# Layer-1 weight scaling and its add transfers one group of tiles earlier, layer-2 adds at every second output tile

### Which function is being tuned?

```python
h = tok(x)                                  # local attention on every second token: 32 x 64 x 192
h = h + attn(layernorm(h))                  # a scan over 64 steps, state W, b per head
h = h + ffn(layernorm(h))
# attn, one step
Z  = k @ W + b
g  = grad_of_layernorm_l2(Z, v - k)
W  = W - e * outer(k, g);  b = b - e * g
out = q + layernorm(q @ W + b)
# ffn: eight experts, two per token
W1 = w_fast1 + m_gate1 * w_slow1 + h_fast1  # per expert, 192 x 768
hid = square(relu(x @ W1 + b1))
W2 = w_fast2 + m_gate2 * w_slow2 + h_fast2  # per expert, 768 x 192
acc = acc + gate * (hid @ W2 + b2)
```

### Which lines change?

The scalings of a pair's six pieces stand one group earlier: those of the first pair among the evictions of the normalized tiles 10 to 15, those of pair g + 1 in group g. The adds of w_fast1 follow: the first pair's is issued ahead of the loop over the tiles, and at the end of groups 0 to 2 the h_fast1 add of that group's pair and the w_fast1 add of the next. Of the nine layer-1 adds that stood in the second to fourth blocks of the scan, the three of the last h_fast1 stand in the last block, at its steps 2, 3 and 4, behind a wait for all 28 adds before them; the other six stand in the preparation. In the output stage the h_fast2 adds stand at tiles 4, 6, 8, 10, 12 and 14 instead of 2 to 9, and two come behind the last tile.

```diff
--- before.py
+++ after.py
@@ -500,6 +500,7 @@
                 for part in range(3):
                     add_w1_part(c, n, part)
 
+            add_w1(0, "w_fast1")
             for i in range(NT):
                 if i == NT // 2:
                     eng.wait_ge(hd_done, 2 * NG)
@@ -511,10 +512,9 @@
                 if i == 0:
                     eng.wait_ge(w_in, 16 * NW)
                 eng.tensor_tensor(qst[:, i % 4, :], qst[:, i % 4, :], btok[:, :], ALU.add).then_inc(qb_out, 1)
-                if i % 4 == 3 and 4 < i < NT - 1:
-                    add_w1(i // 4 - 1, "h_fast1")
                 if i % 4 == 3 and i < NT - 1:
-                    add_w1(i // 4, "w_fast1")
+                    add_w1(i // 4, "h_fast1")
+                    add_w1(i // 4 + 1, "w_fast1")
 
             eng.wait_ge(qv_done, NT)
             for k in range(2):
@@ -551,13 +551,10 @@
                     eng.wait_ge(mnb_in, 16 * H * NG)
                     eng.tensor_tensor(mn[:, 2 * BLK:S, :], mn[:, 2 * BLK:S, :],
                                       eta96[:, 2 * BLK:S].unsqueeze(2).broadcast_to([R, S - 2 * BLK, MW]), ALU.mult).then_inc(mnb_out, 1)
-                if i in (1, 2, 3):
-                    if J == 1:
-                        add_w1_part(2, "h_fast1", i - 1)
-                    if J == 2:
-                        add_w1_part(3, "w_fast1", i - 1)
-                    if J == 3:
-                        add_w1_part(3, "h_fast1", i - 1)
+                if J == NB - 1 and i in (2, 3, 4):
+                    if i == 2:
+                        eng.wait_ge(w_acc, 16 * (21 + E - 1))
+                    add_w1_part(3, "h_fast1", i - 2)
                 if J >= 4 and (i == 1 or i == 3 and J < NB - 1):
                     add_w2(2 * (J - 4) + i // 2, "w_fast2")
 
@@ -577,10 +574,12 @@
                 y_tile(i)
                 if i == 0:
                     add_w2(E - 1, "w_fast2")
-                if i == 2:
+                if i == 4:
                     eng.wait_ge(w_acc, 16 * (24 + E))
-                if 2 <= i < E + 2:
-                    add_w2(i - 2, "h_fast2")
+                if i >= 4 and i % 2 == 0:
+                    add_w2(i // 2 - 2, "h_fast2")
+            for e in (E - 2, E - 1):
+                add_w2(e, "h_fast2")
 
 
             eng.wait_ge(zq_done, NT)
@@ -1165,6 +1164,13 @@
             eng.activation(std0[:, :], mv[:, :, 1], ACT.Sqrt, bias=epsc[:, 0:1]).then_inc(std_out, 1)
             eng.wait_ge(rt_prep, 1)
             eng.activation(emb[:, DR + 1:DR + 2], emb[:, DR:DR + 1], ACT.Sqrt).then_inc(std_out, 1)
+            def scale(w, m):
+                eng.activation(w, w, ACT.Copy, scale=m).then_inc(w_sc, 1)
+
+            def scale_w1(n):
+                e, m = divmod(n, 3)
+                scale(w1[:, e, HH * m:HH * (m + 1)], mg[:, 0, e:e + 1])
+
             def silu(g):
                 cols = slice(512 * g, 512 * (g + 1))
                 eng.wait_ge(hd_done, 2 * g + 2)
@@ -1175,16 +1181,14 @@
                 for i in range(4 * g, 4 * g + 4):
                     eng.wait_ge(xnT_done, i + 1)
                     eng.activation(xnTs[:, i, :, :], bank[i % 2][:, 0:2 * P].rearrange("p (c t) -> p c t", c=2), ACT.Copy).then_inc(xnT_out, 1)
+                    if i == 10:
+                        eng.wait_ge(rt_in, 16 * 17)
+                        eng.wait_ge(w1_in, 16 * 12)
+                    if i >= 10:
+                        scale_w1(i - 10)
                 if g == 1 or g == 2:
                     silu(g - 1)
             EVAC = [2, 3, 4, 5]
-
-            def scale(w, m):
-                eng.activation(w, w, ACT.Copy, scale=m).then_inc(w_sc, 1)
-
-            def scale_w1(n):
-                e, m = divmod(n, 3)
-                scale(w1[:, e, HH * m:HH * (m + 1)], mg[:, 0, e:e + 1])
 
             def scale_w2(n):
                 e, m = divmod(n, 3)
@@ -1209,10 +1213,8 @@
                     if i >= 4:
                         eng.wait_ge(q_st[i % 4], 16 * (i // 4))
                     eng.activation(qst[:, i % 4, :], bank[6 + i % 2][:, 0:D], ACT.Copy).then_inc(qt_out, 1)
-                    if i == 0:
-                        eng.wait_ge(rt_in, 16 * 17)
-                        eng.wait_ge(w1_in, 16 * 12)
-                    scale_w1(6 * g + i % 4)
+                    if g < NG - 1:
+                        scale_w1(6 * (g + 1) + i % 4)
                 far_evac(0, g)
                 if g == NG - 1:
                     eng.wait_ge(prep_mm, 4)
@@ -1226,8 +1228,8 @@
                     eng.activation(kqm[HD:P, row:row + 4, 0, :],
                                    bank[m % 2][0:S, :].rearrange("p (r c t) -> p r c t", c=2, t=S)[:, :, 0, :],
                                    ACT.Copy, scale=-1.0, bias=-1.0).then_inc(km_out, 1)
-                    if m % NGR in (1, 3):
-                        scale_w1(6 * g + 4 + m % NGR // 2)
+                    if g < NG - 1 and m % NGR in (1, 3):
+                        scale_w1(6 * (g + 1) + 4 + m % NGR // 2)
                     if g == NG - 1 and m % 2 == 1:
                         km_rows(eng, g, m % NGR // 2)
                 if g + 2 < NG:
```

### What did one profiled run look like?

How to read it: one execution, slowest core, us unless ns; L and a number is a source line. 1 busy time by engine, 2 the same in 40 slices (tenths; PEclk the granted TensorE clock), 3 DMA queues, 4 the chain that set the end, 5 groups by cost and what they waited for, 6 DMA issues and landing times.

```text
span 669.7 us, 14825 instructions
## 1 busy us (share of the span) xinstructions
PE 544.8 (81%) x4410; PEld 399.2 (60%) x4411; DVE 374.6 (56%) x1449; ACT 343.1 (51%) x1106; POOL 295.6 (44%) x326
## 2 busy tenths in 40 slices
PE   6958999998579787978745988813999999999991
PEld 4833576456245344544333777613889899999981
DVE  5791145244466576677672878777444545555440
ACT  3534235435377687788774667620444445444440
POOL 1030124332347656776523955115265655556541
PEclk9979669977688789898857789956999999999997
DMA  4291059995358447534537994150132323233224
GB/s 137 57 300 56 24 94 132 160 205 79 55 99 164 92 102 159 84 62 61 87 48 173 165 159 102 49 163 24 23 48 49 47 49 52 44 55 47 49 35 112
DMA packets 92687, 61.98 MB, mean 93 GB/s; under 512 B 43618, under 2 KB 88147, under 8 KB 92595
## 3 DMA queue, kind: packets, MB, share of 16 engines
q0 software_dynamic: 24512, 27.83, 26.0%
q1 hardware_dynamic: 65048, 32.57, 20.9%
q10 hardware_dynamic: 3067, 0.87, 0.6%
HBM read 43.94 MB, written 15.70 MB: 89 GB/s over the span
## 4 chain that ended last, share of the span: by engine, by line
PE 50%; DVE 13%; issue 10%; ACT 10%; DMA 8%; POOL 6%; DVEq 1%; SPq 1%; POOLq 0%; ACTq 0%
PE bank L1123 11%; PE bank L1107 7%; PE bank L1112 4%; PE bank L900 4%; ACT Gst L1279 3%; ACT SQJ L1249 3%; PE bank L984 2%; ACT sc L1252 2%; DVE JK L1545 2%; PE bank L889 2%; PE bank L877 2%; DVE M L1553 2%; PE bank L888 2%; DVE Wv_ L1539 2%; PE bank L878 2%
## 5 line engine op out<-in xcount | busy, mean ns | idle before, releaser
L626 POOL DMA_INDIRECT acc_d<-arena,idx x39 | 61.9, 1586 | 81.0 <-DVE arena L1788 74.5
L1123 PE MATMUL bank<-arena 128*128 x468 | 85.3, 332 | 3.8 <-issue 2.4
L1123 PEld LDWEIGHTS bank<-arena 128*128 128x128 f32 x468 | 75.0, 190 | 8.5 <-issue 7.5
L1773 DVE TENSOR_TENSOR arena<-bank,b1c 128x384 f32<-128x384 f32 x78 | 39.8, 552 | 56.4 <-PE bank L1112 56.4
L984 PE MATMUL bank<-PRS,ident 128*96 128x512 f32 (+1 forms) x98 | 58.7, 688 | 14.0 <-POOL PRS L544 12.1
L544 POOL TENSOR_TENSOR PRS<-M,MY 96x512 f32<-96x512 f32 (+1 forms) x56 | 62.0, 1115 | 17.1 <-DVE M L1553 17.1
L1107 PE MATMUL bank<-arena 128*128 128x128 f32 x468 | 60.0, 279 | 1.4 <-DVE arena L1773 0.9
L535 POOL TENSOR_TENSOR PRS<-M,MY 96x384 f32<-96x384 f32 (+5 forms) x48 | 31.7, 661 | 66.0 <-DVE M L1553 64.2
L1107 PEld LDWEIGHTS bank<-arena 128*128 128x128 f32 x468 | 58.4, 195 | 2.0 <-DVE arena L1773 1.1
L1346 ACT ACTIVATE arena<-bank 128x256 f32<-128x256 f32 x39 | 15.0, 384 | 85.8 <-PE bank L1099 85.8
L1357 ACT ACTIVATE arena<-arena 128x384 f32<-128x384 f32 x78 | 36.5, 515 | 31.6 <-PE bank L1123 31.6
(11 more groups left out here) (322 smaller groups left out, 1278.2 us busy)
## 6 DMA issues: line engine op xcount, KB each, us to landing
arena<-in_L_ffn_w_slow SPq DMA_DIRECT2D x8, 576.0 KB, 6.0
arena<-in_L_ffn_w_fast POOLq DMA_DIRECT2D x8, 576.0 KB, 7.7
arena<-in_L_ffn_h_fast POOLq DMA_DIRECT2D x8, 576.0 KB, 7.6
arena<-in_L_ffn_w_slow SPq DMA_DIRECT2D x4, 768.0 KB, 7.6
arena<-in_L_ffn_w_fast POOLq DMA_DIRECT2D x4, 768.0 KB, 8.9
arena<-in_L_ffn_h_fast POOLq DMA_DIRECT2D x4, 768.0 KB, 8.4
arena<-in_L_ffn_w_slow SPq DMA_DIRECT2D x8, 192.0 KB, 8.0
hmix_d<-arena SPq DMA_DIRECT2D x1, 1536.0 KB, 14.4
```

The source lines that it names most:

```text
L626: eng.indirect_dma_start(out=acc_d, out_offset=IndirectOffsetOnAxis(ap=idx[:, s:s + 1], axis=0), in_=YO[s % 4], in_offset=None, compute_op ...
L1123: mm = eng.matmul(bank[7][:, 0:D], HT2[:, P * c:P * (c + 1)], W2[:, ds(e * (KH * D) + D * c, D)], start=c == 0, stop=c == KH - 1)
L1773: eng.tensor_tensor(RL[:, HH * m:HH * (m + 1)].rearrange("p (c n) -> p c n", n=P), bank[m][:, 0:HH].rearrange("p (c n) -> p c n", n=P), b1 ...
```

### How fast was the old version?

| quantity | before |
|---|---|
| time, median of 3 runs | 670.6 us (661.02 to 673.59) |
| profiled execution, its own time | 671.5 us |
| span of that execution's records | 669.7 us |
| TensorE busy / weight loads | 544.8 us / 399.2 us |
| VectorE / ScalarE / GpSimd busy | 374.6 / 343.1 / 295.6 us |
| mean granted TensorE clock | 0.864 |
| preparation / scan / output stage, about | 45 to 177 / 177 to 355 / 355 to 421 us |

### Did it help?

Change in run time: -0.98%.

| | before | after |
|---|---|---|
| time, median of 20 runs each | 668.69 us (661.02 to 675.28) | 661.37 us (654.97 to 670.3) |
| ratio, 95% interval | | 0.9902 (0.9876 to 0.9928) |
| profiled execution, its own time / span | 671.5 / 669.7 us | 660.4 / 658.7 us |
| start of the scan (first PRS product) | 177.06 us | 172.86 us |
| scan, to the first product of `y_tile` | 180.61 us | 178.82 us |

The medians differ by 7.3 us.

A forecast was written before the change was run, and what follows sets the result against it. Bounds: TensorE almost without a gap in preparation, a serial four-engine chain in the scan, waits through GpSimd in the output stage. 5 - 3.5 + 6 - 1.5 = 6 us, from 670.6 to 664.5 us, between 653 and 674.

The forecast's parts named there:

- Output stage, 6 us: Output stage: spreading the h_fast2 adds and putting two behind the last tile gives back 6 us together.
- 0.7 us a tile: Output stage: adds at every second tile save GpSimd 0.7 us per tile, some 5 us, part given back by TensorE.
- the hold of 6.61 us ahead of the last add: Output stage: the last add holds GpSimd 6.61 us ahead of the eleventh tile; most of it should be hidden.
- a wait of 4.33 us for a q load: Output stage: a q load holds GpSimd 4.33 us; with the transfers spread, most of it should be hidden.
- Scan, 5 us against 3.5 us: Scan: nine issues leaving the second to fourth blocks give 5 us; a wait in the last block costs 3.5 us.
- a wait in the last block: Scan's last block: the new parts wait for a layer-2 add to land, making GpSimd's next product late; charged 3.5 us.
- Preparation, plus 1.5 us: Preparation: ScalarE's six scalings among the last normalized tiles' evictions may wait for the weights, costing 1.5 us.
- The strongest way to the other side: Last block's wait costs its whole 7.7 us; TensorE sets the output stage's pace, nothing comes back there: about 675 us.

### Why was the prediction right in size, and where it was wrong?

The prediction was 664.5 us, from 670.6 (its terms add up to 664.6); the time fell from 668.69 to 661.37 us. The main cause is the output stage: with the h_fast2 adds spread over it, and nothing else changed, the kernel took 661.76 us, and the stage fell from 59.44 to 53.72 us. The stage was held by the bytes of the packed adds: they delayed a store that VectorE waited for.

- **Output stage, 6 us: the size was right by luck, the step to it was wrong.** The prediction's step was that GpSimd sets the pace with 3.3 us a tile, 1.4 of it for an issue, so that an issue at every second tile is worth 0.7 us a tile; the hold of 6.61 us ahead of the last add and a wait of 4.33 us for a q load were to be mostly hidden on top. None of the three was the main loss. From the fourth to the ninth tile they came every 3.27 us before and every 3.18 us with the change, 0.1 us less instead of 0.7, and from the seventh on every 3.83 us; the prediction counted ten tiles at 3.3 us, where the trace of before has five such intervals. Issuing at every tile again, in half adds with the same bytes over the same tiles, left the stage at 54.43 us. Moving the held add alone behind the last tile left the stage at 59.35 us and the time at 670.11 us. And the wait for the q load ends before the first of these adds is issued; it was 4.33, 3.05 and 2.80 us in three traces with packed adds, and 2.84 to 3.56 us in five with spread or small ones.
- **What the loss was instead: the transfers.** A sixth of the bytes, with the eight issues where they had been, brought the stage to 53.39 us. From the end of that q load's wait to the last tile it took 48.69, 50.06 and 51.22 us in the three traces with packed adds, and 43.06 to 43.94 us in the five others; 5.4 of the 6.1 us between the profiled executions of before and after lie there. Packed at one add of 576 KB per tile, the adds kept the DMA engines at a share of 1.3, and VectorE, about to write the fourth normalized tile, waited for the store out of the buffer that it writes: 2.22 us before, 3.81 us with the held add moved, 2.10 us with the output stage of the changed kernel put back. In all three the write began within 0.1 us of the landing of the store's second transfer, which came 6.6, 6.0 and 6.2 us after its issue; in the five others it landed in 1.8 to 3.6 us, and there was no such wait. GpSimd's pace had a smaller share: SyncE issues this store behind a q load that waits for GpSimd's eighth tile, 6.0 us after the tile was written before and 4.7 us with the change.
- **What the wait cost.** TensorE ran short of work behind it (busy for 5.20 us before, and 4.17 us with the held add moved, of the 8 us from 386 to 394 us), and its clock over the next 8 us was 0.61 and 0.56, between its levels of 1.2 and 2.4 GHz, against 1.00 in the runs with spread or small adds. From the tenth tile to the last it took 26.69 us before and 22.99 us with the change, 3.7 us for a wait of 2.22 us; how much of the rest the clock took is not measured apart.
- **The queues.** The wait stood at a store that SyncE issues, the bytes came from adds that GpSimd issues. The Trainium skill, "DMA: Bandwidth & Descriptors", section "Issuing engines are not separate DMA queues", states that transfers from any engine run on the same 16 DMA engines and interleave. The runs agree: cutting GpSimd's bytes took VectorE's wait away. On the clock, the Trainium skill, "TensorE: Matmul & The Clock Gate", section "HAM oscillation — how this bites in real kernels", describes waits for DMA after which TensorE goes on at the lower clock. Here TensorE stood behind VectorE's wait for a DMA, and the 0.61 and 0.56 are in line with it.
- **What limits the stage now.** VectorE is busy for 7.5 of 8 us, and a tile takes 3.83 us. TensorE's records cover 7.9 of 8 us too, but the chain of waits runs mostly on VectorE there, with steps of 0.3 us on ScalarE. The prediction had named TensorE as the engine that would take part of the gain back; it was VectorE.
- **Scan, 5 us against 3.5 us: right in kind, and they cancel.** The prediction gave 5 us for the adds that leave the second to fourth of the scan's eight blocks, and charged 3.5 us for a wait in the last block. The second block, from its first product to the next block's, took 24.95, 24.35, 25.45 and 25.85 us in four kernels with the old scan, and 20.15, 22.13, 21.06 and 20.16 us in four with the adds gone: 4.3 us by the means. The last block and the way to the first tile took 27.63 us instead of 23.72, so the wait cost 3.9 us. With the last h_fast1 add back in the fourth block it took 23.74 us, and the kernel 657.07 us. The third and fourth blocks are shorter by 1.8 and 0.5 us by the means, but the first block, which the change leaves alone, varies from 21.93 to 24.86 us, so no gain is shown in them.
- **Preparation, plus 1.5 us: over-sized.** The prediction let ScalarE wait for the weights ahead of its six scalings among the last normalized tiles. It did not wait; from its second silu to its first copy of keys out of PSUM it took 4.91 us instead of 4.40, 0.5 us more.
- **The strongest way to the other side** had the wait in the last block cost 7.7 us and the output stage bring nothing; the wait cost 3.9 us, since GpSimd reached it 2.3 us after the add's issue and stands idle 1.76 us at that step without it too, and the stage was held neither by GpSimd nor by TensorE.
- **What stays open.** The change without its output stage took 671.5 us in four runs, where the blocks above would leave it near the time before. The holds of GpSimd ahead of some adds (6.61 us before, 2.87 and 5.52 us after) were moved, not explained; each of the nine in all traces ended 0.2 to 0.8 us after the add before it had landed, but at other adds GpSimd did not wait for that.

### What carries over to other kernels?

When background transfers stand in a pipelined stage, look first at the DMA share and at the stores and loads of the stage that wait behind them, not only at the issuing engine's time: here one add per 7.7 us instead of 3.3 gave over 5 us of stage, and moving the held add gave nothing. An idle time of the issuing engine, however long, is worth only what no other engine is already waiting for beside it: 6.61 us of hold was worth nothing. A counter that all adds share makes a wait for one add a wait for the newest: here that cost 3.9 us of a serial scan, and standing the add where its predecessors have long landed removes it.

### What did the runs show of the hardware?

- The issue of an add took GpSimd 1.45 us for 576 KB, 1.28 us for 288 KB and 0.87 us for 96 KB, in rows of 768 bytes each: the time falls far less than the bytes.
- One such add per 3.3 us brought the DMA engines to a share of 1.28 to 1.31 and 202 to 209 GB/s, and a small store from SyncE then landed 6.0 to 6.6 us after its issue; with one per 7.7 us they stood at 0.8 and 140 GB/s, and the same store landed in 2.6 to 3.6 us.
- A wait can cost more than its length. From the tenth to the last tile the changed kernel took 22.99 us; the kernel before took 26.69 us with a wait of 2.22 us, and with the held add moved 27.98 us with one of 3.81 us. In these two TensorE had been busy for 5.20 and 4.17 of 8 us around the wait, and its granted clock over the next 8 us was 0.61 and 0.56.
